# Three engines share log1p's correction in a state-space scan

**Profiler page.** How to read it: one execution, slowest core, us unless ns; L and a number is a source line. 1 busy time by engine, 2 the same in 40 slices (tenths; PEclk the granted TensorE clock), 3 DMA queues, 4 the chain that set the end, 5 groups by cost and what they waited for, 6 DMA issues and landing times. The chain is left out here.

```text
span 458.7 us, 8398 instructions
## 1 busy us (share of the span) xinstructions
PE 406.7 (89%) x2732; PEld 282.6 (62%) x2732; DVE 353.1 (77%) x566; ACT 266.7 (58%) x488; POOL 280.4 (61%) x216
## 2 busy tenths in 40 slices
PE   5899898999896977999799989989998997888885
PEld 5347343444456767987797879879974554434442
DVE  5688665673689788999999999998886974375652
ACT  2410555563158799799989997967902013455543
POOL 6205255544245698997999799978851034765543
PEclk9999999999998998999999999999999999999999
DMA  8977026742524333454455445744300724333311
GB/s 267 365 185 238 24 65 203 251 149 91 183 93 28 84 119 76 111 134 130 134 109 135 131 119 114 138 131 139 105 22 0 232 73 139 85 91 122 103 38 46
DMA packets 52153, 57.37 MB, mean 125 GB/s; under 512 B 17418, under 2 KB 36686, under 8 KB 52113
## 3 DMA queue, kind: packets, MB, share of 16 engines
q1 hardware_dynamic: 47968, 46.31, 36.1%
q0 software_dynamic: 4144, 10.54, 7.9%
HBM read 41.66 MB, written 16.48 MB: 127 GB/s over the span
## 5 line engine op out<-in xcount | busy, mean ns | idle before, releaser
L514 POOL TENSOR_TENSOR gs<-hs,c_sb 128x1024 f32<-128x1024 f32 x63 | 148.3, 2371 | 25.0 <-DVE hs L1389 12.6
L1389 DVE TENSOR_TENSOR_SCAN hs<-da,bank 128x1024 f32<-128x1024 f32 x64 | 144.5, 2275 | 8.6 <-PE bank L1009 6.7
L642 ACT ACTIVATE da<-dt_sb,a_neg 128x511 f32<-128x511 f32 x128 | 84.3, 712 | 9.2 <-DVE hs L1389 7.9
L1026 PE MATMUL bank<-ident,gs 128*128 128x128 f32 x504 | 66.4, 276 | 0.9 <-POOL gs L514 0.4
L658 ACT ACTIVATE dbx_t<-dtx_t,h_sb 128x256 f32<-128x256 f32 x141 | 60.2, 497 | 1.6 <-DVE dtx_t L1358 1.4
L1026 PEld LDWEIGHTS bank<-ident,gs 128*128 128x128 f32 x504 | 57.2, 142 | 3.2 <-POOL gs L514 2.1
L1002 PE MATMUL bank<-ident,dbx_t 128*128 128x128 f32 x320 | 43.4, 280 | 11.3 <-DVE hs L1389 9.5
L851 PE MATMUL bank<-xnT,w_gu 128*128 128x512 f32 x112 | 50.2, 595 | 0.0
L468 POOL DMA_INDIRECT da<-rows,row_token x29 | 30.6, 1056 | 30.1 <-issue 30.1
L579 ACT ACTIVATE th<-bank,da 128x256 f32<-128x256 f32 x36 | 17.0, 472 | 51.5 <-PE bank L890 26.3
L890 PE MATMUL bank<-w_gu,tt 128*128 x72 | 35.5, 616 | 12.8 <-issue 7.7
(11 more groups left out here) (177 smaller groups left out, 812.2 us busy)
## 6 DMA issues: line engine op xcount, KB each, us to landing
c_sb<-c_dram SPq DMA_DIRECT2D x64, 256.0 KB, 3.4
rows<-xn_no SPq DMA_DIRECT2D x8, 516.0 KB, 5.5
diag_dram<-dbx_t SPq DMA_DIRECT2D x6, 512.0 KB
routing<-diag_dram SPq DMA_DIRECT2D x12, 256.0 KB, 3.6
slot_m<-diag_dram SPq DMA_DIRECT2D x12, 256.0 KB, 3.6
rows<-xn_no SPq DMA_DIRECT2D x1, 2064.0 KB, 9.6
x_sb<-in_x SPq DMA_DIRECT2D x4, 512.0 KB, 5.6
w_gu<-in_gate_w SPq DMA_DIRECT2D x2, 1024.0 KB
```

The source lines that it names most:

```text
L514: nc.gpsimd.tensor_tensor(gs[:, s % 2], hs[:, s % RING], c_sb[:, s % RING].unsqueeze(1).to_broadcast([P, KC, L]), ALU.mult).then_inc(sc_g, 1)
L642: nc.scalar.activation(da[:, s % RING, k, 1:L], dt_sb[:, k, seq(s // N)][:, 1:L], ACT.Exp, scale=a_neg[:, k, s % N:s % N + 1]).then_inc(sc ...
L1026: mm = nc.tensor.matmul(YA[k][:, i * P:(i + 1) * P], products[:, k, i * P:(i + 1) * P], ident[:], start=(s % N == 0 and i == 0), stop=(s % ...
L1389: nc.vector.tensor_tensor_scan(hs[:, s % RING].rearrange(flat), da[:, s % RING].rearrange(flat), DBX[s % 2][:, :, :].rearrange(flat), 0.0, ...
```

**Timings so far.**

| what | before |
| --- | --- |
| median of 3 runs | 462.72 us (461.94 to 465.28) |
| the profiled execution's own time | 460.45 us |
| its span in the trace | 458.7 us |
| TensorE busy | 406.7 us (89%) |
| VectorE busy | 353.1 us (77%) |
| GpSimd busy | 280.4 us (61%) |
| ScalarE busy | 266.7 us (58%) |
| batch 0 of the scan, from its second state | 149.0 to 199.2 us |
| batch 1 | 199.2 to 246.1 us |
| batch 2 | 246.1 to 292.0 us |
| batch 3 | 292.0 to 339.0 us |

**Reference program.**

```python
def _L0_attn_ref(x, W_x, W_dt, b_dt, A_log, D):
    x_proj = x @ W_x.T
    dt_x, Bm, Cm = jnp.split(x_proj, [R, R + N], axis=-1)
    dt = jax.nn.softplus(dt_x @ W_dt.T + b_dt)
    A = -jnp.exp(A_log)
    dA = jnp.exp(jnp.einsum('bld,dn->bldn', dt, A))
    dBx = jnp.einsum('bld,bln,bld->bldn', dt, Bm, x)
    ...
        h = dA_t * h + dBx_t
        y_t = jnp.einsum('bdn,bn->bd', h, C_t)
    ...
x = x + 0.5 * _L0_ffn_ref(_layernorm(x, axis=-1), ...)
x = x + _L0_attn_ref(_layernorm(x, axis=-1), ...)
x = x + 0.5 * _L0_ffn_ref(_layernorm(x, axis=-1), ...)
```

**Patch.** For the three projections that are made during the scan, ScalarE makes 1 + w and then (1 + w) - 1 in two passes over 128 x 1024, GpSimd subtracts that from w in one operation, ScalarE's logarithm now writes over w, and VectorE is left with the two last additions of each half. The first projection, before the scan, stays as it was. The positions of these steps in each engine's program move, and so does the share of the outer products: VectorE makes 9 tiles in batch 0 (7 before), none in batches 1 and 2 (4 each before) and 2 in batch 3 (4 before). In batch 0 the diagonal states are 5, 7, ... 15 in place of 4, 6, ... 14.

```diff
-    BY_DVE = ((2, 2, 2, 1) + (0,) * 12,) + ((1, 1, 1, 1) + (0,) * 12,) * 3
-    DIAG = (4, 6, 8, 10, 12, 14)
+    BY_DVE = ((2, 2, 2, 2, 1) + (0,) * 11,) + ((0,) * 16,) * 2 + ((1, 0, 1, 0) + (0,) * 12,)
+    DIAG = ((5, 7, 9, 11, 13, 15),) + ((4, 6, 8, 10, 12, 14),) * 3
...
-            AT = [max(t - 1, 4) for t in BY_PE]
+            AT = [t - 1 for t in BY_PE]
...
+            def project_lost(b):
+
+                pool.wait_ge(pj_w, b)
+                nc.gpsimd.tensor_tensor(log_w, w_exp[:], log_w, ALU.subtract).then_inc(pj_rest, 1)
+
             def scan(b):
...
+                    if b + 1 < BATCH and n == 5 + int(b == 0):
+                        project_lost(b + 1)
                     pool.wait_ge(sc_h, s + 1)
...
+            def project_u(b):
+
+                act.wait_ge(pj_exp, b + 1)
+                act.wait_ge(pj_sum, KC * b)
+                nc.scalar.activation(log_w, w_exp[:], ACT.Identity, bias=1.0).then_inc(pj_u, 1)
+                act.wait_ge(pj_u, b)
+                nc.scalar.activation(log_w, log_w, ACT.Identity, bias=-1.0).then_inc(pj_w, 1)
+
             def project_ln(b):
 
-                act.wait_ge(pj_exp, b + 1)
-                if b > 0:
-                    act.wait_ge(pj_sum, KC * b)
-                nc.scalar.activation(log_w, w_exp[:], ACT.Ln, bias=1.0).then_inc(pj_ln, 1)
+                if b == 0:
+                    act.wait_ge(pj_exp, 1)
+                    nc.scalar.activation(log_w, w_exp[:], ACT.Ln, bias=1.0).then_inc(pj_ln, 1)
+                else:
+                    act.wait_ge(pj_rest, KC + b)
+                    nc.scalar.activation(w_exp[:], w_exp[:], ACT.Ln, bias=1.0).then_inc(pj_ln, 1)
...
                     if b == 0 and n == 4:
                         project_exp(1)
-                    if b == 0 and n == 6:
+                        project_u(1)
+                    if b == 0 and n == 8:
                         project_ln(1)
...
                     if 0 < b < BATCH - 1 and n == 3 + late:
                         project_exp(b + 1)
-                    if 0 < b < BATCH - 1 and n == 4 + late:
+                        project_u(b + 1)
+                    if 0 < b < BATCH - 1 and n == 7:
                         project_ln(b + 1)
...
             def project_dt(b, k):
 
                 dve.wait_ge(pj_ln, b + 1)
-                dve.wait_ge(pj_rest, KC * b + k + 1)
-                nc.vector.tensor_tensor(pj_bank(b, k), log_w[:, k], pj_bank(b, k), ALU.add).then_inc(pj_sum, 1)
+                if b == 0:
+                    dve.wait_ge(pj_rest, k + 1)
+                    total = pj_bank(b, k)
+                    nc.vector.tensor_tensor(total, log_w[:, k], pj_bank(b, k), ALU.add).then_inc(pj_sum, 1)
+                else:
+                    dve.wait_ge(pj_rest, KC + b)
+                    dve.wait_ge(pj_max, KC * (b + 1))
+                    total = log_w[:, k]
+                    nc.vector.tensor_tensor(total, w_exp[:, k], total, ALU.add).then_inc(pj_sum, 1)
                 dve.wait_ge(pj_sum, KC * b + k + 1)
-                nc.vector.tensor_tensor(dt_sb[:, k, seq(b)], pj_bank(b, k), dt_sb[:, k, seq(b)], ALU.add).then_inc(pj_dt, 1)
+                nc.vector.tensor_tensor(dt_sb[:, k, seq(b)], total, dt_sb[:, k, seq(b)], ALU.add).then_inc(pj_dt, 1)
...
-                    if more and n in (5 + late, 7 + late):
-                        project_w(b + 1, (n - 5) // 2)
-                    if more and n in (6 + late, 8 + late):
-                        project_dt(b + 1, (n - 6) // 2)
+                    if more and n in (7 + late, 8 + late):
+                        project_dt(b + 1, n - 7 - late)
```

More of the change, by code:

```diff
@@ L51, in macaron_kernel @@
     STATES = BATCH * N
-    BY_DVE = ((2, 2, 2, 1) + (0,) * 12,) + ((1, 1, 1, 1) + (0,) * 12,) * 3
-    DIAG = (4, 6, 8, 10, 12, 14)
+    BY_DVE = ((2, 2, 2, 2, 1) + (0,) * 11,) + ((0,) * 16,) * 2 + ((1, 0, 1, 0) + (0,) * 12,)
+    DIAG = ((5, 7, 9, 11, 13, 15),) + ((4, 6, 8, 10, 12, 14),) * 3
+    BLOCKS = 6
     DIAGS = 2
-    BY_PE = [s for s in range(STATES) if s % N in DIAG]
-    PLAIN = [s for s in range(STATES) if s % N not in DIAG]
+    BY_PE = [s for s in range(STATES) if s % N in DIAG[s // N]]
+    PLAIN = [s for s in range(STATES) if s not in BY_PE]
     DRAINS = (9,)
@@ L70, in macaron_kernel @@
     c_dram = nc.dram_tensor("c_dram", [BATCH, N, L], F32, kind="Internal").ap()
-    diag_dram = nc.dram_tensor("diag_dram", [2, len(DIAG), P, LT, P], F32, kind="Internal").ap()
+    diag_dram = nc.dram_tensor("diag_dram", [2, BLOCKS, P, LT, P], F32, kind="Internal").ap()
     out_flat = out.rearrange("b l d -> (b l) d")
@@ L226, in macaron_kernel @@
         a_ready = sem("a_ready")
-        pj_all, pj_copy, pj_bt, pj_btc, pj_z, pj_abs, pj_max, pj_exp, pj_w, pj_rest, pj_ln, pj_sum, pj_dt, pj_tp, pj_dtx = (
-            sem(f"pj_{s}") for s in ("all", "copy", "bt", "btc", "z", "abs", "max", "exp", "w", "rest", "ln", "sum", "dt", "tp",
+        pj_all, pj_copy, pj_bt, pj_btc, pj_z, pj_abs, pj_max, pj_exp, pj_u, pj_w, pj_lost, pj_rest, pj_ln, pj_sum, pj_dt, pj_tp, pj_dtx = (
+            sem(f"pj_{s}") for s in ("all", "copy", "bt", "btc", "z", "abs", "max", "exp", "u", "w", "lost", "rest", "ln", "sum", "dt", "tp",
                                      "dtx"))
@@ L231, in macaron_kernel @@
         zero_set, diag_zero = sem("zero_set"), sem("diag_zero")
-        diag_b = [sem(f"diag_b{j}") for j in range(len(DIAG))]
+        diag_b = [sem(f"diag_b{j}") for j in range(BLOCKS)]
         diag_in = [sem(f"diag_in{u}") for u in range(DIAGS)]
@@ L347, in diag_clear @@
             def diag_clear(u):
-                for j in range(0, len(DIAG), 2):
+                for j in range(0, BLOCKS, 2):
                     sp.wait_ge(ff_yc, 6 + 5 * u + j)
@@ L356, in diag_write @@
                 if j == 0 and b < 2:
-                    sp.wait_ge(diag_zero, 16 * len(DIAG))
+                    sp.wait_ge(diag_zero, 16 * BLOCKS)
                 if j == 0 and b >= 2:
-                    last_load(len(DIAG) * (b - 1) - 1)
+                    last_load(BLOCKS * (b - 1) - 1)
                 tile = diag_dram[b % 2, j]
                 sp.dma_start(bass.AP(tensor=tile.tensor, offset=tile.offset, ap=[[LT * P + 1, P], [P, LT], [1, 1]]),
-                             b_t[:, b, :, DIAG[j]:DIAG[j] + 1], allow_slow_non_contiguous=True).then_inc(diag_b[j], 16)
+                             b_t[:, b, :, DIAG[b][j]:DIAG[b][j] + 1], allow_slow_non_contiguous=True).then_inc(diag_b[j], 16)
             def last_load(c):
@@ L369, in diag_load @@
             def diag_load(c):
-                b, j = divmod(c, len(DIAG))
+                b, j = divmod(c, BLOCKS)
                 sp.wait_ge(diag_b[j], 16 * (b + 1))
@@ L397, in _ @@
                 if s == 3:
-                    for j in range(len(DIAG)):
+                    for j in range(BLOCKS):
                         diag_write(0, j)
@@ L622, in project_abs @@
                 if b > 0:
-                    act.wait_ge(pj_rest, KC * b)
+                    act.wait_ge(pj_sum, KC * b)
                 nc.scalar.activation(w_exp[:, k], pj_bank(b, k), ACT.Abs, bias=b_sb[:, k:k + 1]).then_inc(pj_abs, 1)
@@ L629, in project_exp @@
                 nc.scalar.activation(w_exp[:], w_exp[:], ACT.Exp, scale=-1.0).then_inc(pj_exp, 1)
-            def project_ln(b):
-                act.wait_ge(pj_exp, b + 1)
-                if b > 0:
-                    act.wait_ge(pj_sum, KC * b)
-                nc.scalar.activation(log_w, w_exp[:], ACT.Ln, bias=1.0).then_inc(pj_ln, 1)
+            def project_u(b):
+                act.wait_ge(pj_exp, b + 1)
+                act.wait_ge(pj_sum, KC * b)
+                nc.scalar.activation(log_w, w_exp[:], ACT.Identity, bias=1.0).then_inc(pj_u, 1)
+                act.wait_ge(pj_u, b)
+                nc.scalar.activation(log_w, log_w, ACT.Identity, bias=-1.0).then_inc(pj_w, 1)
+            def project_ln(b):
+                if b == 0:
[4 more added lines that the diff above has]
+                    nc.scalar.activation(w_exp[:], w_exp[:], ACT.Ln, bias=1.0).then_inc(pj_ln, 1)
             def decay(s):
@@ L651, in outer @@
                 if s == 0:
-                    act.wait_ge(diag_zero, 16 * len(DIAG))
+                    act.wait_ge(diag_zero, 16 * BLOCKS)
                 if turned_before(s):
@@ L1339, in project_w @@
                     dve.wait_ge(pj_max, KC * (b + 1))
[L1340 to L1343, removed]
+                nc.vector.tensor_scalar(pj_bank(b, k), w_exp[:, k], 1.0, -1.0, ALU.add, ALU.add).then_inc(pj_lost, 1)
+                dve.wait_ge(pj_lost, k + 1)
                 nc.vector.tensor_tensor(pj_bank(b, k), w_exp[:, k], pj_bank(b, k), ALU.subtract).then_inc(pj_rest, 1)
@@ L1367, in outer @@
                 if s == 0:
-                    dve.wait_ge(diag_zero, 16 * len(DIAG))
+                    dve.wait_ge(diag_zero, 16 * BLOCKS)
                 if turned_before(s):
```

**Predicted.** The prediction took the fullest engine to bound each scan batch: about +2 us in batches 1 and 2, less about 1 us for VectorE's shorter waits, +1 us in sum. It forecast 463.5 us, in 458.5 to 469.

**Outcome.** The kernel now needs 2.3% more time.

The kernel became slower: 474.0 us (median of 10 runs, 470.75 to 475.97) where the kernel before took 462.42 us (10 runs, 461.11 to 467.26) beside it. The ratio is 1.023, with a 95% interval of 1.0191 to 1.0268. The profiled execution took 471.97 us, its span is 470.0 us.

The account below looks back on a forecast made before the run.

Parts of the forecast that it names:

- no change within 1%: The whole kernel's time staying within 1% of the kernel before, given a chance of 0.47.
- the chain ScalarE, GpSimd, ScalarE, VectorE: In the scan's projections, three hand-overs before step sizes are ready, wanted only in the next batch; no cost was added.
- The sum by the fullest engine: In the scan, the fullest engine goes from 45.8 to 47.1 us in batch 1, 45.2 to 46.0 in batch 2: about +2 us.
- GpSimd's unbroken row: In the scan, GpSimd's eight products follow without a gap, leaving no hole for the subtraction of 2.38 us.
- The outer products: In batches 1 and 2, four tiles move from VectorE to ScalarE, costing ScalarE 1.7 us by an estimate.
- VectorE's relief: Less work on VectorE should shorten its waits early in each batch, by about 1 us in all.

**Why the prediction was wrong.**

The forecast was 463.5 us, within 458.5 to 469, with no change within 1% as the likeliest case. It was 474.0 us, a ratio of 1.023 (1.019 to 1.027).

**The main cause.** VectorE works through its program in order, and its closing additions of the next batch's step sizes stand between two recurrences. The change makes them wait for a logarithm that ends later: 10.9 us after the start of the exponential in batch 1, where it was 4.65 us. VectorE idles 2.09, 6.38 and 4.19 us for it in batches 0, 1 and 2, 12.7 us in all; in the kernel before, its list of waits has none for the logarithm. Over these three batches VectorE works 8.0 us less than in the kernel before and idles 17.1 us more, and the batches are 9.1 us longer.

That a late logarithm is enough for a loss of this size is shown by two kernels with equal work, both without ScalarE's two passes and without GpSimd's subtraction. With the logarithm behind three states' work or four, as in the change, it takes 469.9 us, 1.024 times the kernel before (1.015 to 1.034); with the logarithm where it was before the change, 460.9 us, 1.001 times (0.997 to 1.005). These 9.0 us stand beside the 11.6 us that the change lost. VectorE waits 10.8 us for the logarithm in the first and 0.2 us in the second; the closing additions, which met GpSimd's work at other moments, account for another 2.1 us; against that, other waits came up in the second.

In the changed kernel the logarithm is late for two reasons. In batch 1 the subtraction that it has to follow ends 5.7 us after the exponential's start. With the table load (1.28 us) and the logarithm (1.06 us) directly behind that, the logarithm would end 8.0 us after it, an estimate from the durations in the trace. So about 3.3 of the 6.2 us more are the new chain itself, and 2.9 us are the logarithm's place behind other states' work.

**The step that failed.** The prediction said that the chain ScalarE, GpSimd, ScalarE, VectorE has three hand-overs before the step sizes are ready, "but those are wanted only in the next batch", and so put the wait at nothing. The step sizes are; the logarithm isn't. It is wanted where VectorE's additions stand in the program, right after state 7 in batches 1 and 2, and all recurrences behind them wait with them: 12.7 us in all. The diff showed it: in ScalarE's program the logarithm stands two states later than before in batch 1 and three in batch 2, VectorE's first addition only one.

**The sum by the fullest engine.** The prediction added up busy times in batches 1 and 2: ScalarE to 47.1 and 46.0 us, GpSimd to 46.5 and 44.7. They came out at 47.5 and 46.8, and 46.6 and 47.2, so these terms were about right, but for GpSimd in the longer batch 2, where two operations more than before fall into the window, one of them the subtraction. VectorE, put at 41.4 and 40.8 us, came out at 43.4 and 43.3. But the batches took 51.8 and 50.4 us, more than any engine is busy. A sum of busy times can't see a wait between two programs.

**GpSimd's unbroken row.** The prediction said that GpSimd's products follow each other without a gap and leave no hole for the subtraction. The subtraction costs 2.35 us where 2.38 were forecast, and in batch 1 GpSimd has no gap for 36 us behind it. This is a second chain beside the first. With the subtraction cut to 0.25 us the kernel took 474.7 us, 1.029 times the kernel before (1.020 to 1.038), and with VectorE's additions of batches 1 and 2 moved back two states, so that they no longer wait for the logarithm, 472.6 us, 1.024 times (1.017 to 1.032), as slow as the change. In the latter the wait of batch 1 moved on: a recurrence waited 4.70 us for transposes that stood in TensorE's order behind the adding up of GpSimd's late product. With both edits that wait was 1.28 us and the kernel took 468.6 us, 1.015 times (1.007 to 1.023). So neither chain is the whole price of the changed kernel, and how it divides between them isn't shown: each edit also moved VectorE's additions against GpSimd's work, and the later additions brought new waits of 1.87 us in batches 1 and 2.

**The outer products.** The prediction counted the outer-product tiles that ScalarE takes over, 1.7 us in each of batches 1 and 2, as a cost. With the new shares and the new diagonal states alone the kernel took 460.3 us, 0.999 times the kernel before (0.995 to 1.003).

**VectorE's relief.** The prediction credited about 1 us for shorter waits, and took the closing additions (two for each half of the tile) as unchanged. They are not. They had one input in PSUM and took 0.67 to 0.70 us each; now the sum is kept in SBUF, both inputs lie there, and they take 0.66 to 1.16 us: four of them took 3.1, 3.9 and 3.5 us in batches 0, 1 and 2, for 2.7 each. In the kernel without the correction's work and with the early logarithm, four of them took 5.3, 6.2 and 3.4 us, where all eight operations on VectorE took 5.5 us a batch before the change: in batches 0 and 1 nearly the whole relief from the correction, or more than it, was spent there.

**What stays open.** Batches 0 to 2 hold 9.1 us of the 11.3 between the two traces. The scan also began 3.9 us later, in a part that the change doesn't touch but for one tile; five kernels with the same program up to there began it only 0.9 to 1.7 us later than the kernel before, so most of this is likely chance, which isn't shown. The changed kernel with all its work and an earlier logarithm wasn't tried. The logarithm writes over w, so it can't go ahead of GpSimd's subtraction, which in batch 1 ended 2.9 us before the logarithm's table load; by that, an estimate, an earlier place could take 2.9 of the 6.38 us of waiting there. Additions with one input left in PSUM weren't tried either.

**What to carry to other kernels.**

When work is handed from one in-order engine to others, look for the place in its program where it takes the result back, and count in the other engines' programs what now stands ahead of that result; an operation that "is needed only later" blocks everything behind it from the moment its turn comes. A relieved engine gains nothing if it stands idle where it takes the result back. When one edit removes a wait and the time doesn't move, look what ended the next wait before dropping the theory: here a second chain stood right behind the first, and only a pair of kernels with equal work and one operation moved showed what the first costs by itself.

**What the hardware showed that was not expected.**

VectorE's addition of two tensors in SBUF (128 x 512, float32) took 0.66 us where GpSimd was idle when it began, and up to 2.9 us beside GpSimd's product of 128 x 1024. The length went by the moment: of the 72 such operations in the traces of the changed kernel and its variants (a few of them a maximum of the same shape), 31 began while a product was under way, and 29 of them ended 0.55 us after that product, the other two 0.61 and 0.65 us after it. Those that began while GpSimd worked on its smaller normalisation (128 x 256) took 0.69 to 0.93 us, but for two that began within 0.02 us of a product's start and took 2.90 and 2.91 us. GpSimd pays too: its normalisation took 1.65 us in place of 1.23, its product up to 2.86 in place of 2.35. The same addition with one input in PSUM took 0.67 to 0.70 us all through the kernel before, where GpSimd was as busy (44.1 us of batch 1's 46.9). The Trainium skill, GPSIMD Engine Reference, section 1. Specifications, says that GpSimd's SBUF interfaces are shared with VectorE and contended by VectorE instructions with two SBUF inputs; the trace agrees, by 2.57 us with a product under way against 0.66.

Less work on GpSimd didn't help these additions. With the subtraction cut to 0.25 us the four closing ones went from 3.90 to 6.89 us in batch 1 and from 3.46 to 6.44 us in batch 2: the first of them now began 0.3 us into a product of 2.35 us, where in the changed kernel it began 1.7 us into one.
